# Recurrence of an RWKV layer: gated results transposed one chunk later and behind the state update, the norm's Ln and Exp ahead of the state's copies

## What was changed

The transposes of a gated result are issued three chunks after its own chunk instead of two, and behind the state update of their iteration instead of ahead of it. The waits on the shared bank are shifted to match. On ScalarE the norm's Ln and Exp now stand ahead of the two copies of the state, and the emptying of the gated transposes stands ahead of the square. The store of four finished chunks is issued at another iteration.

```diff
--- before.py
+++ after.py
@@ -868,9 +868,10 @@
         e.wait_ge(s("p2_dv"), c - 2)
         sync_chunk(e, m, s, c)
         sync_gate(e, m, s, c - 1)
-        if c % 4 == 3 and c >= 7:
-            sync_yt(e, m, s, c // 4 - 1)
+        if c % 4 == 0 and c >= 8:
+            sync_yt(e, m, s, c // 4 - 2)
     sync_gate(e, m, s, NC - 1)
+    sync_yt(e, m, s, NC // 4 - 2)
     sync_yt(e, m, s, NC // 4 - 1)
 
 
@@ -918,7 +919,7 @@
     RQ, KK = m.rqc[c % 3], m.kkc[c % 3]
     bank = m.pb[T_BANK].bitcast(BF16)
     wait_chunk_loaded(e, s, c)
-    e.wait_ge(s("p2_yt"), c - 3)
+    e.wait_ge(s("p2_yt"), c - 4)
     for j in range(8):
         i = t.transpose(bank[:, j * 128:(j + 1) * 128], KK[:, j * 128:(j + 1) * 128], m.identb)
     i.then_inc(s("p2_tm"), 1)
@@ -966,7 +967,7 @@
     t = e.e
     bank = m.pb[T_BANK].bitcast(BF16)
     e.wait_ge(s("p2_fin"), c + 1)
-    e.wait_ge(s("p2_kkt"), min(c + 4, NC))
+    e.wait_ge(s("p2_kkt"), min(c + 5, NC))
     e.wait_ge(s("p2_yt"), c)
     for j in range(8):
         i = t.transpose(bank[:, j * 128:(j + 1) * 128], m.yng[c % 2][:, j * 128:(j + 1) * 128], m.identb)
@@ -980,47 +981,47 @@
     e.wait_ge(s("p1_g"), 8 * NT)
     pe_scores2(e, m, s, 0)
     pe_update2(e, m, s, 0)
-    for c in range(NC + 2):
+    for c in range(NC + 3):
         if c + 1 < NC:
             pe_scores2(e, m, s, c + 1)
         if c < NC:
             pe_out2(e, m, s, c)
-        if c >= 2:
-            pe_turn2(e, m, s, c - 2)
         if c + 1 < NC:
             pe_update2(e, m, s, c + 1)
+        if c >= 3:
+            pe_turn2(e, m, s, c - 3)
 
 
 def act_p2(e, m, s):
     sc = e.e
     e.wait_ge(s("p2_sz"), 2)
-    for c in range(-1, NC + 2):
+    for c in range(-1, NC + 3):
         if c + 1 < NC:
             e.wait_ge(s("p2_tm"), c + 2)
             e.wait_ge(s("p2_um"), c)
             sc.activation(m.kkt[(c + 1) % 2], m.pb[T_BANK].bitcast(BF16), AF.Copy).then_inc(s("p2_kkt"), 1)
+        if 0 <= c - 1 < NC:
+            p = c - 1
+            e.wait_ge(s("p2_red"), p + 1)
+            sc.activation(m.st2[p % 2], m.st2[p % 2], AF.Ln, scale=1.0 / 64, bias=m.cc[GN_EPS]).then_inc(s("p2_rs"), 1)
+            e.wait_ge(s("p2_rs"), 2 * p + 1)
+            sc.activation(m.st2[p % 2], m.st2[p % 2], AF.Exp, scale=-0.5).then_inc(s("p2_rs"), 1)
         if c + 1 < NC:
             e.wait_ge(s("p2_S"), 2 * (c + 1) + 1)
             e.wait_ge(s("p2_ym"), c)
             for o in range(2):
                 sc.activation(m.Sbf[(c + 1) % 2].rearrange("p (ct o e) -> p ct o e", ct=8, o=2)[64 * o:64 * o + 64, :, o, :],
                               m.Sst[64 * o:64 * o + 64, :].rearrange("p (ct e) -> p ct e", ct=8), AF.Copy).then_inc(s("p2_sbf"), 1)
-        if 0 <= c - 1 < NC:
-            p = c - 1
-            e.wait_ge(s("p2_red"), p + 1)
-            sc.activation(m.st2[p % 2], m.st2[p % 2], AF.Ln, scale=1.0 / 64, bias=m.cc[GN_EPS]).then_inc(s("p2_rs"), 1)
-            e.wait_ge(s("p2_rs"), 2 * p + 1)
-            sc.activation(m.st2[p % 2], m.st2[p % 2], AF.Exp, scale=-0.5).then_inc(s("p2_rs"), 1)
+        if c >= 3:
+            p = c - 3
+            e.wait_ge(s("p2_ytm"), p + 1)
+            e.wait_ge(s(f"p2_yst{(p // 4) % 2}"), 16 * (p // 8))
+            sc.activation(m.yt[(p // 4) % 2].rearrange("p (g t) -> p g t", g=8)[:, :, (p % 4) * 128:(p % 4 + 1) * 128],
+                          m.pb[T_BANK].bitcast(BF16).rearrange("p (g t) -> p g t", g=8), AF.Copy).then_inc(s("p2_yt"), 1)
         if 0 <= c < NC:
             e.wait_ge(s("p2_ysb"), c + 1)
             e.wait_ge(s("p2_red"), c)
             sc.activation(m.sq2, m.ysb[c % 2], AF.Square).then_inc(s("p2_sq"), 1)
-        if c >= 2:
-            p = c - 2
-            e.wait_ge(s("p2_ytm"), p + 1)
-            e.wait_ge(s(f"p2_yst{(p // 4) % 2}"), 16 * (p // 8))
-            sc.activation(m.yt[(p // 4) % 2].rearrange("p (g t) -> p g t", g=8)[:, :, (p % 4) * 128:(p % 4 + 1) * 128],
-                          m.pb[T_BANK].bitcast(BF16).rearrange("p (g t) -> p g t", g=8), AF.Copy).then_inc(s("p2_yt"), 1)
 
 
 def dve_masks2(e, m, s, c):
```

## What the kernel has to compute

```python
# per core: xn = layernorm(x); r, k, v, g = projections; decay from a small MLP
def step(S, inp):                       # 16 heads, S is 64 x 64 per head
    r_t, k_t, v_t, d_t = inp
    kv = k_t[..., :, None] * v_t[..., None, :]
    y = jnp.einsum('bhi,bhij->bhj', r_t, S + u[None, :, :, None] * kv)
    return (d_t[..., None] * S + kv, y)
_, ys = jax.lax.scan(step, S0, (rT, kT, vT, dT))
yn = group_norm(y per head) * ln_w + ln_b
s = (yn * g) @ Wo
gate = silu(ffn_ref(xn))                # two layers of local attention and a gated MLP
out = x + s * gate
```

## Where the time went without the edit

| what | value |
|---|---|
| median of 3 runs | 2505.72 us (2503.94 to 2531.3) |
| profiled execution, time | 2506.43 us |
| profiled execution, span of the slowest core | 2504.9 us |
| spans of the 8 cores | 2497.7 to 2504.9 us |
| busy share of the span: PE, DVE, ACT, POOL | 77%, 45%, 34%, 15% |
| recurrence, first to last transpose of a gated result | 600.6 to 804.1 us |
| granted TensorE clock in 650 to 700 us | 0.57 |
| in that stretch of 50 us: PE, DVE, ACT, POOL busy | 18.4, 32.9, 15.6, 22.1 us |

### One profiled run, no edit

How to read it: one execution, slowest core, us unless ns; L and a number is a source line. 1 busy time by engine, 2 the same in 40 slices (tenths; PEclk the granted TensorE clock), 3 DMA queues, 4 the chain that set the end, 5 groups by cost and what they waited for, 6 DMA issues and landing times.

```text
span 2504.9 us, 31496 instructions; the slowest of 8 cores (2497.7 to 2504.9 us)
## 1 busy us (share of the span) xinstructions
PE 1933.7 (77%) x10067; PEld 877.0 (35%) x10240; DVE 1136.9 (45%) x1685; ACT 840.0 (34%) x1546; POOL 379.4 (15%) x398
## 2 busy tenths in 40 slices
PE   0159988962334788867899999978786799999998
PEld 0113333331222233322344444433332244444444
DVE  1568879854665433345222222344334522222355
ACT  0313323332332567753111100256775311120022
POOL 1001011023444000154100000000015410001000
PEclk9979999985555889988999999988998899999999
DMA  9401111155332000000322124300000032215344
GB/s 166 128 0 43 52 42 43 53 140 112 85 85 59 9 9 1 13 14 9 51 34 42 32 47 67 52 15 9 1 16 12 9 51 34 43 31 87 65 150 157
DMA packets 93487, 129.42 MB, mean 52 GB/s; under 512 B 42032, under 2 KB 59568, under 8 KB 93328
## 3 DMA queue, kind: packets, MB, share of 16 engines
q0 software_dynamic: 28928, 71.05, 16.3%
q1 hardware_dynamic: 64400, 56.35, 7.5%
HBM read 156.48 MB, written 29.36 MB: 74 GB/s over the span
## 4 chain that ended last, share of the span: by engine, by line
PE 64%; DVE 12%; issue 9%; ACT 6%; DMA 3%; POOL 2%; SPq 1%; DVEq 1%; ACTq 0%; POOLq 0%
PE ps L1770 22%; PE pw L1900 9%; PE pw L1221 4%; PE pw L738 4%; PE ps L1958 3%; PE pw L1283 2%; PE ps L1264 2%; PE pw L762 2%; PE pw L1982 2%; PE ps L1269 2%; DMA arena<-x 2%; PE ps L710 1%; DVE arena L497 1%; DMA arena<-v_d 1%; POOL arena L1745 1%
## 5 line engine op out<-in xcount | busy, mean ns | idle before, releaser
L1770 PE MATMUL ps<-arena 128*128 128x512 bf16 x2760 | 616.3, 382 | 36.5 <-DVE arena L1788 33.1
L1770 PEld LDWEIGHTS ps<-arena 128*128 128x128 bf16 x2816 | 275.2, 98 | 377.0 <-issue 48.0
L1788 DVE SCALAR_TENSOR_TENSOR arena<-ps,arena 128x512 bf16<-128x512 f32 x176 | 131.5, 749 | 464.6 <-ACT arena L1781 464.6
L1781 ACT ACTIVATE arena<-ps,arena 128x512 bf16<-128x512 f32 x176 | 120.9, 687 | 521.4 <-PE ps L1770 521.3
L1900 PE MATMUL pw<-arena 128*128 128x512 bf16 x1035 | 227.1, 379 | 1.1
L1409 ACT ACTIVATE arena<-ps,arena 128x512 bf16<-128x512 f32 (+1 forms) x448 | 204.4, 524 | 29.3 <-PE ps L1269 27.4
L1548 DVE TENSOR_TENSOR arena<-pw,arena 64x512 bf16<-64x512 f32 x64 | 44.1, 688 | 236.2 <-ACT arena L1424 236.2
L1900 PEld LDWEIGHTS pw<-arena 128*128 128x128 bf16 x1056 | 103.3, 98 | 124.6
L1757 POOL DMA_DIRECT2D arena<-w1p x44 | 23.5, 536 | 706.7 <-PE ps L1770 416.5
L762 PE MATMUL pw<-arena 128*128 128x512 bf16 x500 | 121.0, 388 | 8.3 <-ACT arena L674 5.4
L1221 PE MATMUL pw<-arena 128*128 128x512 bf16 x494 | 125.4, 397 | 2.6 <-DVE arena L1916 1.2
(11 more groups left out here) (181 smaller groups left out, 2751.1 us busy)
## 6 DMA issues: line engine op xcount, KB each, us to landing
arena<-w1p POOLq DMA_DIRECT2D x44, 512.0 KB, 5.1
arena<-w2p POOLq DMA_DIRECT2D x32, 352.0 KB, 5.7
arena<-x SPq DMA_DIRECT2D x16, 512.0 KB, 5.7
arena<-x POOLq DMA_DIRECT2D x16, 512.0 KB, 4.0
out<-arena SPq DMA_DIRECT2D x16, 512.0 KB, 2.8
arena<-wqkv POOLq DMA_DIRECT2D x2, 3072.0 KB, 25.6
kk_d<-arena SPq DMA_DIRECT2D x32, 128.0 KB, 1.8
rq_d<-arena SPq DMA_DIRECT2D x32, 128.0 KB, 1.8
```

The costliest lines, as they stand in the source:

```text
L1770: i = e.e.matmul(m.pb[2 * (n % 2) + a], y.w1[p % 4][:, k * 256 + a * 128:k * 256 + a * 128 + 128], m.xn_at(k, t * 512, 512), start=(k == 0 ...
L1781: e.e.activation(y.ggb[n % 2], m.pb[2 * (n % 2) + 1], AF.Gelu, bias=y.b1v[:, 2 * p + 1:2 * p + 2]).then_inc(s("g_gg"), 1)
L1788: e.e.scalar_tensor_tensor(y.h4[p][:, t * 512:(t + 1) * 512], m.pb[2 * (n % 2)], y.b1v[:, 2 * p:2 * p + 1], y.ggb[n % 2], ALU.add, ALU.mul ...
```

## A guess before measuring

VectorE, the engine with the most work, was taken to bound the recurrence, idle twice a chunk. Removing 70 us of waits, less about 2 us for last chunks, 3 us overlap and 8 us loads, leaves 57 us: 2449 us, range 2435 to 2470.

## Timing with the edit

The kernel now needs 2.8% less time.

The changed kernel takes 2441.22 us (median of 4 runs), against 2518.51 us for the kernel before in the same comparison. They are 2438.57, 2439.38 and 2443.06 us for the changed kernel and 2503.94, 2505.72 and 2531.3 us for the kernel before; the ratio is 0.9716, 95% interval 0.9638 to 0.9793. Read from the closest of them, the step is about 65 us. The profiled execution took 2439.38 us, with a span of 2437.8 us (core 5); before it was 2506.43 and 2504.9 us.

A forecast was written before the change was run, and what follows sets the result against it.

The forecast's parts named there:

- The ring through the shared bank: Gating, TensorE's transposes, ScalarE's emptying, keys' transposes, scores, masks: VectorE waits 3.06 us a chunk; transposing a chunk later cuts it.
- Two waits that add up: VectorE's waits in the recurrence: 36.8 us for scores and 33.3 us for Exp go, together 70 us.
- VectorE as the new limit: In the recurrence, VectorE without both waits would need about 9.9 us a chunk, where a chunk took 15.17 us.
- The path of the scores: From the state's add through update and transposes to the masks: about 4.8 us, while VectorE still has some 6.8 us of work.
- The loads behind the store: Chunks used some 8 us after their load is issued come late behind each store of four chunks: 8 us taken off.
- 3 us for GpSimd beside VectorE: In the recurrence, new overlap of GpSimd with VectorE: 3 us taken off the gain.
- 2 us for the last two chunks: At the recurrence's end no masks hide Exp: about 2 us taken off the gain.
- The other side: Triple-buffered loads can't follow 10 us chunks, VectorE slows; chunks stay 15.2 to 15.5 us, about 2510 us; within 1%: 0.04, slower: 0.01.

The follow-up runs named there:

- The later turn alone: Changed kernel with Ln and Exp put back behind the state copies, gated results still transposed a chunk later and behind the update: 2464.45 us profiled, ratio 0.9884.

## Review

### Why the prediction was right, and which terms were off

The prediction gave 2449 us with a range of 2435 to 2470 us; about 2440 us were measured.

**The main cause.** VectorE has the most work in the recurrence and stood idle twice in each ordinary one of the 16 chunks: 3.06 us until the new scores had come and 2.24 us until Exp was done. The change takes both waits away. Over the stage, the waits for scores fell from 57.0 to 22.2 us and those for Exp, in all 16 chunks, from 36.8 to 1.8 us, together 69.8 us, of which 3.5 us lie ahead of the first norm. What is left of the waits for scores is one early wait, 20.7 us behind a load, which the kernel before has too (20.2 us), and 1.5 us. An ordinary chunk takes 9.70 us instead of 15.17. The recurrence became 67.5 us shorter (first to last norm: 230.3 against 162.8 us) and the kernel's span 67.1 us.

**The ring through the shared bank: right.** The prediction said that the wait for scores closes a ring: gating on VectorE, transposes of its result on TensorE, emptying on ScalarE, then the keys' transposes and the scores in the bank so freed. When each gated result was transposed twice, the kernel before lost 0.86 us a chunk and 14 us in all, and the changed one nothing. The ring is cut by the lag and not by the new place: with the lag and the old place ahead of the state update the kernel took 2439.5 us; with the new place and no lag its two fastest runs took 2472.3 and 2472.8 us, and the wait for scores was still 2.95 us a chunk.

Two things moved along with the lag and were not run alone: ScalarE empties the gated transposes ahead of the square, and the store of four chunks is issued at another iteration. The traces speak against a share of either in the 3 us. No ordinary chunk of either kernel waits for a load. In the kernel before the square ended at 674.97 us and ScalarE then stood idle for 2.66 us, until TensorE had made the transposes, so the square was not in their way.

The bank is only a part of the ring: in the kernel before TensorE waited 0.70 us a chunk for ScalarE to empty it, and the rest of the 3.06 us comes from TensorE's own order, in which the keys' transposes and scores stand behind transposes that wait for the gating. By these numbers two separate banks without the lag would have brought some 0.7 us a chunk (an estimate; no run had them).

**Two waits that add up: right.** Taken alone, Ln and Exp ahead of the state copies gave 2475.4 us, and the wait for scores stayed at 3.06 us. The later turn alone gave 2464 and 2472 us in its two fastest runs, and the wait for Exp stayed at 2.24 us. Read from the kernel before at 2505 us, that is 30 us and some 33 to 41 us, beside 65 us for both. Read from first to last norm, where the scatter is less, it is 32.0 us and 39.4 us, beside 67.5 us: they add up but for 4 us. Either one is a wait of the engine that sets the chunk, so its removal shortens the chunk by itself.

**VectorE as the new limit: right.** The prediction put VectorE's own work at about 9.9 us a chunk and said that the scores need about 4.8 us from the state's add, while VectorE has 6.8 us of work. The chunk is now 9.70 us, with 0.17 us idle. The path of the scores was put too short: TensorE has the masks' first scores ready about 5.1 us after the state's add, and VectorE comes to the masks after 6.6 us, so there are 1.5 us of room and not 2. TensorE's lines of an ordinary chunk:

```profile
672.08 1.03 PE L973 MATMUL ps<-arena 128*128 128x128 bf16 x8
674.85 1.01 PE L924 MATMUL ps<-arena 128*128 128x128 bf16 x8 [1.74 <-ACT arena L1019]
675.79 0.71 PE L932 MATMUL ps<-arena 64*128 64x128 bf16 x9
```

The state's add ended at 671.36 us. Where VectorE waits for scores, its masks start 0.71 us after them (688.13 and 688.84 us in the lines below), so they could have started at 676.50 us here; VectorE began them at 677.99. TensorE now waits 1.74 us for the bank, 0.70 us before, because ScalarE makes the two copies of the state (1.28 us) before it empties the bank.

**The loads behind the store: seen rightly, sized at 8 us, worth about 1.5 us.** It was said that chunks would be used soon after their load is issued and come late behind each store of four chunks. They do. The queue of SyncE in the changed kernel (start us, us to issue), and TensorE's keys' transposes that waited:

```profile
677.02 0.33 SPq L903 DMA_DIRECT2D arena<-g2x_d  x1
677.45 1.03 SPq L908 DMA_DIRECT2D yt_d<-arena  x1
678.67 0.43 SPq L883 DMA_DIRECT2D arena<-rq_d  x1
679.15 1.91 SPq L883 DMA_DIRECT2D arena<-kk_d  x1
681.10 2.69 SPq L885 DMA_DIRECT2D arena<-v_d  x1
```

```profile
687.19 1.01 PE L924 MATMUL ps<-arena 128*128 128x128 bf16 x8 [4.38 <-DMA arena<-v_d]
688.13 0.71 PE L932 MATMUL ps<-arena 64*128 64x128 bf16 x9
```

With a store ahead of them, the issue of the three loads ends at 683.79 us, 6.8 us after this list begins; in the next chunk, without a store, the same list takes 2.5 us (686.71 to 689.24). No run moved or left out the store, so that it is the cause is read from this order. TensorE then stood 4.38 us. VectorE lost 1.08 us of it:

```profile
688.84 1.89 DVE L1031 TENSOR_TENSOR arena<-ps,arena 128x512 bf16<-128x512 f32 x3 [1.08 <-PE ps L932]
```

The rest was hidden: TensorE would have waited 1.74 us for ScalarE anyway, and the scores are ready 1.5 us ahead of their masks. Over the stage VectorE lost 1.5 us (22.2 less the early wait of 20.7), in the two chunks behind a store; on the other cores it was 1.5 to 3.1 us. The step that failed is the term of 8 us. The prediction does not say how it came to it; it is the size of a transfer's whole lateness behind two stores (4.4 us each), without the room of 6.8 less 4.8 us that the same prediction had just worked out.

**3 us for GpSimd beside VectorE: nothing measured.** The means of VectorE's instructions in the stage are the same: 677 ns for a mask (684 ns before), 2343 ns for the gating (2364 ns before). GpSimd's product with the values fell under the masks, which it did not before, and the masks did not get slower.

**2 us for the last two chunks: 3.7 us.** The 1.8 us of waiting for Exp that are left there were foreseen. VectorE also waited 1.9 us for GpSimd's product of the last chunk, which it did not before: that product takes 2.9 us there instead of 1.9 and ends at 721.95 us, and VectorE was done with the norm at 720.20.

**What makes up the miss.** The loads were priced 6.5 us too high and the overlap 3 us, the last chunks 1.7 us too low. Some 2 us more came from the chunk being 5.47 us shorter where the two waits make 5.30: behind a wait an instruction does not overlap the one before it, as it does by 0.08 us otherwise (681.84 us against an end at 681.92). Together that is 10 us, and 2449 us missed by 9 to 10.

**The other side.** That the loads could not follow a chunk of 10 us did not come true: after the early wait only the two chunks behind a store waited for one.

### What to carry to other kernels

When two uses share one buffer in turn, look at what the earlier user waits for: if it needs the result of the engine that sets the pace, a ring is closed, and a lag of one iteration cuts it; where it stands in its engine's program matters far less (3 us against 0.1 us a chunk here). Put a small instruction whose input is ready ahead of one that waits for the state of the same iteration. And take the slack off every delay that you charge: a transfer 4.4 us late cost the pacing engine 1.1 us.

### What the runs showed of the hardware

VectorE's gating reads two operands from SBUF, and it and GpSimd's instructions hold each other up: the one that starts second takes longer. In an ordinary chunk of the changed kernel GpSimd is first:

```profile
713.46 2.36 POOL L1103 TENSOR_TENSOR arena<-arena 128x1024 f32<-128x1024 f32 x1 [2.18 <-DVE arena L1074]
714.37 2.54 DVE L1086 SCALAR_TENSOR_TENSOR arena<-arena 128x1024 bf16<-128x1024 f32 x1
715.97 3.14 POOL L1105 TENSOR_TENSOR arena<-arena 128x1024 f32<-128x1024 f32 x1
```

At the end of the stage the gating of the chunk before the last starts 0.2 us ahead of GpSimd's instruction, and then each engine works alone:

```profile
728.56 1.21 DVE L1086 SCALAR_TENSOR_TENSOR arena<-arena 128x1024 bf16<-128x1024 f32 x1
728.78 3.19 POOL L1103 TENSOR_TENSOR arena<-arena 128x1024 f32<-128x1024 f32 x1 [1.23 <-DVE arena L1074]
732.12 2.34 POOL L1105 TENSOR_TENSOR arena<-arena 128x1024 f32<-128x1024 f32 x1
734.70 1.23 DVE L1086 SCALAR_TENSOR_TENSOR arena<-arena 128x1024 bf16<-128x1024 f32 x1 [4.92 <-POOL arena L1105]
```

Alone the gating takes 1.23 us; started first it takes 1.21 us, and GpSimd's instruction 3.19 instead of 2.36. Started second it takes 2.54 us and ends 1.09 us after GpSimd's instruction (716.91 against 715.82), about its own length, as if it had waited for it; GpSimd's next one, begun meanwhile, takes 3.14 instead of 2.34. The masks and the sum of output and value term, which read one operand from PSUM, show no such cost: the latter takes 1.21 us while GpSimd works beside it, and 1.21 us at 557.01 us, where GpSimd's last instruction ended at 556.53. The Trainium skill (GPSIMD Engine Reference, Specifications) says that GpSimd's interfaces to SBUF are shared with VectorE and that there is contention with VectorE's instructions that have two inputs in SBUF; the traces agree, with 2.54 us against 1.23 us. No run here took GpSimd's work away, so that the overlap is the cause is read from these lines, not tested. It costs 1.3 us in a chunk of 9.70 us that VectorE now sets alone, and the kernel before paid it too (2.53 us).
